# Another order of the steps of all engines in a four-layer graph network, with the clock-keeping products placed elsewhere

## The diff under test

Each engine's list of calls gets another order. No step is added, dropped or altered, and the number of clock-keeping products stays 12 calls of two products. On TensorE, three calls of `keep_clock` instead of two stand ahead of `neighbours(0)`, and the other three right behind it, ahead of `set_gram`, where they had stood further on. `hidden(0, 0)` and `gram(1)` go ahead of `neighbours(3)`. One `keep_clock_late(0, 0)` goes from the end to between `gather3(2)` and `down3(1, 0)`. On GpSimd `set_bn` goes behind three of the `add_eps`. The lists of ScalarE and VectorE are shown in part.

```diff
@@ -596,36 +596,36 @@
                 pe.matmul(banks[:, 1, 0, :], ones[:], ones[:], start=True, stop=True)
 
 
-            keep_clock(3, 0); keep_clock(3, 1); neighbours(0); set_gram(0); keep_clock(3, 2); set_w1(0)
-            set_gram_b(0); gram(0); neighbours(1); keep_clock(3, 3); keep_clock(3, 4); square_sums(0); neighbours(2)
-            neighbours(3); gram(1); set_prop(0); spread_rms(0); hidden(0, 0); gram(2); square_sums(1)
-            keep_clock(3, 5); gram(3); hidden(0, 1); square_sums(2); square_sums(3); hidden(1, 0); hidden(2, 0)
-            hidden(0, 2); spread_rms(1); hidden(0, 3); spread_rms(2); hidden(3, 0); spread_rms(3); hidden(1, 1)
-            hidden(2, 1); hidden(1, 2); down(0, 0); down(0, 1); hidden(3, 1); down(0, 2); down(0, 3); down(1, 0)
-            hidden(1, 3); hidden(2, 3); hidden(2, 2); hidden(3, 3); hidden(3, 2); down(1, 1); down(1, 2); down(1, 3)
-            x1_t(0); down(2, 0); down(2, 1); down(2, 2); down(3, 0); conv1(0); down(3, 1); down(3, 2); x1_t(1)
-            down(2, 3); messages(0); codes(0); codes(1); down(3, 3); odd_taps(0, 0); odd_taps(0, 1); conv1(1)
-            even_taps(0, 0); even_taps(0, 1); both_taps(0, 0); messages(1); x1_t(2); both_taps(0, 1); odd_taps(1, 0)
-            x1_t(3); odd_taps(1, 1); distances(0); distances(1); gate_x(0, Z_GATE); even_taps(1, 0); even_taps(1, 1)
-            conv1(2); gather(0); both_taps(1, 0); codes(2); codes(3); both_taps(1, 1); messages(2); gather(1)
-            hidden_n(0); conv1(3); gate_x(1, Z_GATE); gate_x(0, R_GATE); gate_nmp(0, R_GATE); gate_nmp(0, Z_GATE)
-            gate_conv(0, R_GATE); messages(3); gate_conv(0, Z_GATE); hidden_n(1); gate_nmp(0, N_GATE)
-            gate_conv(0, N_GATE); gate_x(1, R_GATE); gate_nmp(1, R_GATE); gate_conv(1, R_GATE); gate_nmp(1, Z_GATE)
-            gate_conv(1, Z_GATE); odd_taps(2, 0); spread_inverse(0); spread_inverse(1); odd_taps(2, 1); distances(2)
-            y1_t(0); gate_nmp(1, N_GATE); gate_conv(1, N_GATE); odd_taps(3, 0); odd_taps(3, 1); gather(2)
-            even_taps(2, 0); prop_in(0); even_taps(2, 1); both_taps(2, 0); y1_t(1); hidden_n(2); prop_in(1)
-            both_taps(2, 1); gate_x(2, R_GATE); hop(0, 1); distances(3); hop(1, 1); gate_nmp(2, R_GATE)
-            gate_conv(2, R_GATE); hop(0, 2); gate_x(2, Z_GATE); gate_nmp(2, Z_GATE); gate_conv(2, Z_GATE)
-            gate_nmp(2, N_GATE); hop(1, 2); gate_conv(2, N_GATE); hop(0, 3); hop(1, 3); even_taps(3, 0); gather(3)
-            spread_inverse(2); even_taps(3, 1); both_taps(3, 0); both_taps(3, 1); hidden_n(3); prop_in(2); y1_t(2)
-            gate_x(3, R_GATE); gate_nmp(3, R_GATE); gate_conv(3, R_GATE); gate_x(3, Z_GATE); gate_nmp(3, Z_GATE)
-            gate_conv(3, Z_GATE); gate_nmp(3, N_GATE); gate_conv(3, N_GATE); spread_inverse(3); hop(2, 1)
-            gather3(0); gather3(1); y1_t(3); hop(2, 2); prop_in(3); hop(2, 3); hop(3, 1); hidden3(0, 1)
-            hidden3(0, 0); hop(3, 2); down3(0, 0); hop(3, 3); down3(0, 1); hidden3(1, 0); gather3(2); hidden3(1, 1)
-            down3(1, 0); down3(1, 1); hidden3(2, 1); hidden3(2, 0); last_gather3(3, 0); last_gather3(3, 1)
-            down3(2, 0); down3(2, 1); last_hidden3(3, 0, 0); last_hidden3(3, 0, 1); last_hidden3(3, 1, 0)
-            last_down3(3, 0); last_hidden3(3, 1, 1); last_down3(3, 1); keep_clock_late(0, 0); keep_clock_late(0, 1)
-            keep_clock_late(0, 2); keep_clock_late(1, 0); keep_clock_late(1, 1); keep_clock_late(1, 2)
+            keep_clock(3, 0); keep_clock(3, 1); keep_clock(3, 2); neighbours(0); keep_clock(3, 3); keep_clock(3, 4)
+            keep_clock(3, 5); set_gram(0); set_w1(0); set_gram_b(0); gram(0); neighbours(1); square_sums(0)
+            neighbours(2); hidden(0, 0); gram(1); neighbours(3); set_prop(0); spread_rms(0); square_sums(1)
+            hidden(1, 0); gram(2); gram(3); hidden(0, 1); spread_rms(1); square_sums(2); hidden(0, 2); hidden(1, 1)
+            square_sums(3); down(0, 0); hidden(0, 3); hidden(1, 2); hidden(1, 3); down(0, 1); down(0, 2); down(0, 3)
+            spread_rms(2); down(1, 0); hidden(2, 0); spread_rms(3); down(1, 1); down(1, 2); hidden(2, 1); hidden(3, 1)
+            down(1, 3); hidden(3, 0); hidden(2, 3); hidden(2, 2); x1_t(0); hidden(3, 2); down(2, 0); down(2, 1)
+            hidden(3, 3); down(2, 2); conv1(0); down(3, 0); down(3, 1); down(2, 3); messages(0); down(3, 2)
+            down(3, 3); x1_t(1); odd_taps(0, 0); odd_taps(0, 1); conv1(1); codes(0); codes(1); even_taps(0, 0)
+            messages(1); x1_t(2); even_taps(0, 1); both_taps(0, 0); conv1(2); codes(2); both_taps(0, 1)
+            odd_taps(1, 0); distances(0); x1_t(3); messages(2); odd_taps(1, 1); gather(0); even_taps(1, 0)
+            both_taps(1, 0); distances(1); hidden_n(0); even_taps(1, 1); codes(3); distances(2); conv1(3)
+            odd_taps(2, 0); gather(1); both_taps(1, 1); gate_x(0, Z_GATE); gate_x(0, R_GATE); gate_nmp(0, Z_GATE)
+            gate_nmp(0, R_GATE); gate_conv(0, Z_GATE); gate_conv(0, R_GATE); gather(2); odd_taps(2, 1)
+            gate_nmp(0, N_GATE); gate_conv(0, N_GATE); gate_x(1, Z_GATE); spread_inverse(0); hidden_n(1)
+            even_taps(2, 0); messages(3); even_taps(2, 1); gate_x(1, R_GATE); both_taps(2, 0); hidden_n(2)
+            gate_nmp(1, Z_GATE); gate_conv(1, Z_GATE); gate_nmp(1, R_GATE); gate_conv(1, R_GATE); y1_t(0)
+            gate_x(2, R_GATE); prop_in(0); gate_nmp(1, N_GATE); both_taps(2, 1); hop(0, 1); gate_conv(1, N_GATE)
+            odd_taps(3, 0); spread_inverse(1); gate_x(2, Z_GATE); gate_nmp(2, R_GATE); gate_nmp(2, Z_GATE)
+            gate_conv(2, Z_GATE); odd_taps(3, 1); y1_t(1); gate_conv(2, R_GATE); prop_in(1); hop(0, 2); distances(3)
+            gate_nmp(2, N_GATE); gate_conv(2, N_GATE); even_taps(3, 0); hop(0, 3); spread_inverse(2); hop(1, 1)
+            gather(3); even_taps(3, 1); hop(1, 2); both_taps(3, 0); y1_t(2); hidden_n(3); both_taps(3, 1); hop(1, 3)
+            prop_in(2); gate_x(3, R_GATE); gate_x(3, Z_GATE); gate_nmp(3, R_GATE); gate_conv(3, R_GATE)
+            gate_nmp(3, Z_GATE); gate_conv(3, Z_GATE); gate_nmp(3, N_GATE); gate_conv(3, N_GATE); hop(2, 1)
+            spread_inverse(3); gather3(0); hop(2, 2); gather3(1); y1_t(3); hop(2, 3); hidden3(0, 0); prop_in(3)
+            hidden3(0, 1); hidden3(1, 1); hop(3, 1); down3(0, 0); hop(3, 2); down3(0, 1); hop(3, 3); hidden3(1, 0)
+            gather3(2); keep_clock_late(0, 0); down3(1, 0); down3(1, 1); hidden3(2, 0); hidden3(2, 1); down3(2, 0)
+            last_gather3(3, 0); last_gather3(3, 1); down3(2, 1); last_hidden3(3, 0, 0); last_hidden3(3, 0, 1)
+            last_hidden3(3, 1, 0); last_hidden3(3, 1, 1); last_down3(3, 0); last_down3(3, 1); keep_clock_late(1, 0)
+            keep_clock_late(1, 1); keep_clock_late(0, 1); keep_clock_late(0, 2); keep_clock_late(1, 2)
 
         @block.scalar
         def _(act):
@@ -850,27 +850,26 @@
...
-            high(0); set_gram(0); set_w1(0); full(0); high(1); full(1); high(2); high(3); full(2); full(3)
-            spread_rms(0); silu(0, 0); set_rows(0); set_conv1(0); silu(0, 1); row_sums(0); spread_rms(1)
...
+            high(0); set_gram(0); set_w1(0); full(0); high(1); full(1); high(2); high(3); full(2); spread_rms(0)
+            full(3); silu(0, 0); spread_rms(1); silu(0, 2); set_rows(0); silu(0, 1); silu(1, 0); set_conv1(0)
...
+            hidden3(1, 1); multiple(3, 0); apply2(2); hidden3(1, 0); agg3(2); hidden3(2, 0); apply2(3); hidden3(2, 1)
+            last_agg3(3, 0); last_agg3(3, 1); apply3(0); last_hidden3(3, 0, 0); last_hidden3(3, 0, 1)
+            last_hidden3(3, 1, 0); apply3(1); last_hidden3(3, 1, 1); apply3(2); last_apply3(3, 0); last_apply3(3, 1)
...
@@ -1258,37 +1257,36 @@
...
-            low(0); set_gram(0); set_gram_b(0); product(0); low(1); mean_square(0); set_prop(0); low(2); low(3)
-            set_prop_w(0); product(1); set_bn(0); normalise(0, 0); product(2); product(3); mean_square(1)
...
-            minus_mean(3, 1); leaky_relu(2); hop(3, 1); stats2(2); moments(2, 2); hop(3, 2); agg3(1)
-            minus_mean(2, 2); apply2(2); hop(3, 3); leaky_relu(3); residual3(0); stats3(0); stats2(3); moments(3, 2)
-            agg3(2); moments(0, 3); minus_mean(3, 2); apply2(3); residual3(1); stats3(1); moments(1, 3)
-            minus_mean(0, 3); apply3(0); last_agg3(3, 0); last_agg3(3, 1); residual3(2); stats3(2); minus_mean(1, 3)
-            apply3(1); last_residual3(3, 0); moments(2, 3); last_stats3(3, 0); last_moments3(3, 0)
-            last_residual3(3, 1); minus_mean(2, 3); last_stats3(3, 1); apply3(2); last_moments3(3, 1)
-            last_apply3(3, 0); last_minus_mean(3, 0); last_minus_mean(3, 1); last_apply3(3, 1)
+            low(0); set_gram(0); set_gram_b(0); product(0); low(1); mean_square(0); set_prop(0); product(1); low(2)
+            set_prop_w(0); low(3); mean_square(1); normalise(0, 0); product(2); product(3); normalise(0, 1); set_bn(0)
...
```

(83 more changed lines are left out.)

## The program it belongs to

```python
# x: 128 graphs x 128 nodes x 128 features; adj: 128 x 128 x 128, symmetric pattern
x = _layernorm(x + L0(x, adj))
x = _layernorm(x + L1(x, adj))
x = _layernorm(x + L2(x, adj))
x = _layernorm(x + L3(x, adj))

# L0: agg = eps * x + adj @ x
#     out = silu(rmsnorm(agg @ W1 + b1) * w) @ W2 + b2            (W1: 128 -> 512)
# L1: x_conv = relu(bn(conv17(relu(bn(conv1(x))))) + x)           (17 taps along the nodes)
#     s = x @ w_se.T + b_se;  A = exp(-|s_i - s_j|^2) * adj
#     x_nmp = A @ relu(x @ w_msg.T + b_msg)
#     GRU gates r, z, n of [x_conv, x_nmp] and x
# L2: h = x @ W.T;  P = adj / row sums
#     out = leaky_relu(c0*h + c1*P h + c2*P P h + c3*P P P h + b)
# L3: h = (1 + eps) * x + adj @ x
#     out = relu(h @ W1 + b1) @ W2 + b2                           (W1: 128 -> 256)
```

## The kernel as it stood

| what | us |
|---|---|
| time, median of 3 runs (172.9 to 173.3) | 173.28 |
| span of the profiled execution, slowest core (its own time isn't among the times) | 169.3 |
| spans of the 8 cores | 168.6 to 169.3 |
| TensorE (PE) matmuls busy | 163.7 (97%) |
| VectorE (DVE) busy | 125.9 (74%) |
| ScalarE (ACT) busy | 101.5 (60%) |
| GpSimd (POOL) busy | 69.0 (41%) |
| share of PE in the chain that ended last | 83% |
| granted clock of TensorE, all cores | 0.998 to 1.000 |

### One profiled run, no edit

How to read it: one execution, slowest core, us unless ns; L and a number is a source line. 1 busy time by engine, 2 the same in 40 slices (tenths; PEclk the granted TensorE clock), 3 DMA queues, 4 the chain that set the end, 5 groups by cost and what they waited for, 6 DMA issues and landing times.

```text
span 169.3 us, 3425 instructions; the slowest of 8 cores (168.6 to 169.3 us)
## 1 busy us (share of the span) xinstructions
PE 163.7 (97%) x1214; PEld 151.2 (89%) x1214; DVE 125.9 (74%) x372; ACT 101.5 (60%) x212; POOL 69.0 (41%) x71
## 2 busy tenths in 40 slices
PE   7898999999999999999999999999999998999992
PEld 7898888989999999999889999998999887898992
DVE  0267999998988976116397488573998889899892
ACT  3145759999884754573846640499213586945762
POOL 1265069991420620742003191212589234348231
DMA  6799922100000000000000000000000000000113
GB/s 152 189 290 329 278 95 66 54 12 0 0 4 0 0 4 2 0 4 0 0 0 0 4 2 0 4 0 2 2 4 0 0 0 0 4 0 0 60 70 124
DMA packets 5057, 7.42 MB, mean 44 GB/s; under 512 B 688, under 2 KB 2736, under 8 KB 5040
## 3 DMA queue, kind: packets, MB, share of 16 engines
q1 hardware_dynamic: 4320, 6.72, 13.2%
q10 hardware_dynamic: 720, 0.48, 1.0%
HBM read 6.15 MB, written 1.05 MB: 43 GB/s over the span
## 4 chain that ended last, share of the span: by engine, by line
PE 83%; DMA 5%; DVE 4%; ACT 3%; SPq 2%; issue 1%; POOL 1%; ACTq 0%; DVEq 0%
PE banks L225 17%; PE banks L226 16%; PE banks L227 16%; PE banks L231 12%; PE banks L338 9%; DMA work<-in_x 5%; PE banks L541 3%; PE banks L383 2%; PE banks L366 1%; PE banks L348 1%; PE banks L322 1%; ACT work L760 1%; SPq L252 1%; PE banks L315 1%; PE banks L475 1%; PE banks L482 1%
## 5 line engine op out<-in xcount | busy, mean ns | idle before, releaser
L1310 POOL TENSOR_TENSOR rstd<-ve,minus_half 128x4 f32<-128x4 f32 x15 | 16.0, 1069 | 26.4 <-DVE ve L922 26.0
L236 ACT ACTIVATE halves<-banks 128x512 fp32r<-128x512 f32 (+1 forms) x17 | 9.5, 572 | 12.6 <-PE banks L231 11.0
L338 PEld LDWEIGHTS banks<-w,work 128*128 128x128 f32 x128 | 15.2, 192 | 0.7 <-issue 0.2
L338 PE MATMUL banks<-w,work 128*128 128x128 f32 x128 | 15.7, 276 | 0.0
L225 PE MATMUL banks<-halves,wt_hi 128*128 128x512 f32 x36 | 14.7, 410 | 0.0
L227 PE MATMUL banks<-halves,wt_lo 128*128 128x512 f32 x36 | 14.1, 391 | 0.0
L226 PE MATMUL banks<-halves,wt_hi 128*128 128x512 f32 x36 | 14.0, 390 | 0.0
L1342 POOL TENSOR_TENSOR work<-work 128x512 f32<-128x512 f32 x4 | 5.1, 1283 | 21.3 <-ACT work L708 21.3
L231 PEld LDWEIGHTS banks<-work,factor_points 128*128 128x128 f32 x96 | 11.9, 191 | 1.8 <-DVE work L1079 0.9
L231 PE MATMUL banks<-work,factor_points 128*128 128x128 f32 x96 | 12.9, 279 | 0.5 <-ACT work L760 0.4
L1348 POOL TENSOR_TENSOR work<-work 128x512 f32<-128x512 f32 x4 | 5.1, 1282 | 17.6 <-ACT work L743 17.6
(11 more groups left out here) (215 smaller groups left out, 517.9 us busy)
## 6 DMA issues: line engine op xcount, KB each, us to landing
work<-in_at SPq DMA_DIRECT2D x4, 256.0 KB, 7.0
ad<-in_ad SPq DMA_DIRECT2D x4, 256.0 KB, 6.6
work<-in_x SPq DMA_DIRECT2D x3, 256.0 KB, 7.7
out<-work SPq DMA_DIRECT2D x3, 256.0 KB, 2.2
factor_points<-in_even_taps SPq DMA_DIRECT2D x1, 576.0 KB, 8.5
work<-in_odd_taps SPq DMA_DIRECT2D x1, 512.0 KB, 9.5
work<-in_products_ih SPq DMA_DIRECT2D x1, 384.0 KB, 9.1
w<-in_w SPq DMA_DIRECT2D x1, 256.0 KB, 8.8
```

The costliest lines, as they stand in the source:

```text
L236: return nc.scalar.activation(to, from_, ACT.Copy)
L338: last = pe.matmul(bank_b(k)[:, g, :], tile(("hn0", "hn1", "hn2", "hn3")[c], k)[:, g, :], w2[:, c, :], start=(c == 0 and g == 0), stop=(c ...
L1310: return Q.tensor_tensor(to, base, minus_half[:], ALU.pow)
```

## Measured

Run time went up by 4.7%.

The kernel after takes 181.2 us (median of 4 runs, 181.0 to 181.5), the kernel before 173.2 us beside it: 8.0 us more, a ratio of 1.0467 (95% interval 1.0452 to 1.0482). Executions in which some cores had a mean clock of 0.82 to 0.85 (191.5 us once for the kernel before, 189.2 and 189.6 us for the kernel after) are left out.

A forecast was written before the change was run, and what follows sets the result against it. The prediction took TensorE to bound the kernel, its matmuls filling nearly every microsecond at full clock. Its terms: 173.28 - 1.0 (start waits) - 0.5 (late waits) + 0.45 (late clock-keeping call) = 172.2 us, range 171.0 to 173.7 us.

The forecast's parts named there:

- The change takes no product away, so it can only remove waits of TensorE: Whole kernel: TensorE's matmuls fill nearly every microsecond, so the reordering can only remove its few waits; no size of its own.
- The forecast's way to the other side: From 30 to 40 us, earlier TensorE meets unready steps, loses 1.0 us gain plus 0.7 us: 174.4 us; chance of slower 0.21.
- The two waits of TensorE at the start: Gaps before the first Gram products (0.55 us) and fourth neighbour product (0.45 us), to be filled: 1.0 us gain at best.
- were to be paid later anyway: At the start, three clock-keeping calls moved ahead of the Gram products, 0.45 us each, were claimed to add no extra cost.
- 0.5 us of waits were to go: Fourth layer's entry, 140 to 150 us: half of 0.46 us without a matmul and as much again hidden by modelled ends.
- The late clock-keeping call: One call leaves the tail for a place ahead of layer four's second-group down products, costing up to 0.45 us.

## Looking back

### Why the prediction was wrong

The forecast was 172.2 us, 1.1 us faster, and 171.0 to 173.7 us as the range; it came out 8.0 us slower, at 181.2 us.

The main cause: VectorE and GpSimd meet more often in the new order, and a short VectorE instruction that begins just behind a GpSimd addition or multiplication lasts until that one ends. In the kernel after, the step that works out the shift of a layer norm, 128x4, takes 1.25 us where GpSimd began a 1.29 us addition 0.06 us ahead of it; in the kernel before it takes 0.14 us there (and 0.94 us at its one meeting of this kind). VectorE with the same 372 instructions is busy 133.6 us instead of 125.9 us, and TensorE waits for it. With waits added on GpSimd alone (and one of its norms two places earlier), so that its larger steps begin behind those of VectorE, the kernel after took 173.7 us instead of 181.1 us, and VectorE was busy 127.7 us: 7.4 of the 10.2 us that the two kernels lie apart on that chip. With 12 unread GpSimd additions behind the norms of the kernel before, that one went from 170.9 to 176.6 us. Many of the meetings come of the dependence itself: VectorE's shift step and GpSimd's next step in line can both become ready when GpSimd's norm ends, and in four of the 12 long VectorE instructions of one core GpSimd came first by 0.06 to 0.07 us.

The Trainium skill, page "SBUF — State Buffer", section "Who interferes with whom", names such a cause: VectorE and GpSimd share a pair of SBUF ports, a VectorE instruction contends for it if it is in a 2-port mode, or if it has two SBUF inputs while the GpSimd instruction reads SBUF, and whoever issues first has it for the whole instruction. The traces agree for most pairs: the shift step has two inputs from SBUF and ends with the GpSimd addition, while six normalisations that take one input from PSUM took 4.04 us, 0.67 us each, beside three GpSimd additions in the kernel before. They do not agree for all: late in the kernel before a shift step began 0.07 us behind a GpSimd norm of 128x2 that took 0.70 us and reads SBUF too, and it took 0.15 us all the same. That it is this pair of ports, and not something else that the two engines share, no run here shows.

Point by point:

- "The change takes no product away, so it can only remove waits of TensorE": this is the step that failed. Reordering leaves the work of TensorE alone, but not the duration of VectorE's instructions, which was 7.7 us longer in all, nor the waits, which it can add as well as remove. The forecast's way to the other side (VectorE and ScalarE nearly full from 30 to 40 us, so that TensorE meets steps that aren't ready) had one right engine and the right place: a hidden product at 40 us waits 2.1 us for VectorE, where 0.7 us of new waits were allowed in all. ScalarE was busy only 3.9 of those 10 us. The whole of that rival was 1.1 us over the kernel before, against 8.0 measured, and its cause, a TensorE that arrives earlier, is not what made VectorE late.
- The two waits of TensorE at the start, 0.55 us for a load and 0.45 us for GpSimd, were to be covered by other products, for a gain of 1.0 us. Both went, and the gain did not come. The forecast counted three more clock-keeping calls ahead of the product that waited for the load; they are four, and three of them take 1.3 us together, against the 0.55 us of that wait. That product begins at 9.4 to 10.8 us over the cores instead of 7.8 to 8.8 us, and what VectorE makes of the Gram products is later with it. Moving these calls alone made the kernel before 1.1 us slower, and moving them back made the kernel after 1.0 us faster. That they "were to be paid later anyway" was right for TensorE and wrong for VectorE behind it.
- Late in the span, at the entry of the fourth layer, 0.5 us of waits were to go. Instead PE's busy time from 140 to 150 us fell from 9.54 to 8.33 us of 10; a new wait of 1.1 us there stands behind a VectorE scaling that took 1.56 us beside a GpSimd multiplication, and it was gone, with the same scaling at 0.60 us, when GpSimd's waits were added.
- The forecast has no term for the clock; it was full in the kernel before. It was granted at half (1.2 GHz) for 3.4 us behind the wait of 2.1 us. With ten unread products in that gap it stayed full, and the kernel took 179.65 us instead of 181.1 (on a chip that took 170.84 us for the kernel before, against 170.89 us where the 181.1 was measured): 1.5 us of the loss, a consequence of the wait and no cause of its own. A further stretch at 0.81, of 4.2 us in the slowest core and 15.2 us in four others, cost nothing that can be seen: on another chip it didn't appear, and the span was 179.5 against 179.4 us.
- The late clock-keeping call, put at up to 0.45 us, stands in the trace with 0.37 us from its start to the next product's (162.71 to 163.08 us); what it costs in time was not measured alone.

What stays open: with GpSimd's waits and the calls of the start put back, the kernel takes 173.15 us, still 2.3 us more than the one before (170.9 us). That is the share of the new order itself and of the meetings that are left (VectorE's busy time is 2 us over the kernel before); it was not taken apart. Of the 10.2 us the waits are thus 7.4, the calls of the start 0.55 on top of them, and 2.3 us have no cause shown.

### What to carry to other kernels

When steps are reordered on engines that share something, the durations in the old trace are no longer those of the new order: lay VectorE's and GpSimd's rows beside each other, and look for short VectorE instructions that end with the GpSimd instruction ahead of them. A GpSimd step with slack that becomes ready together with a critical VectorE step is better made to wait for it; here such waits, with one norm moved, gave back 7.4 us. Filler for the clock is free only where nothing that another busy engine needs stands behind it.

### What the runs showed of the hardware

- A VectorE instruction of 128x4 that takes 0.14 us became one of 1.0 to 1.25 us behind a GpSimd addition or multiplication that began 0.06 to 0.07 us earlier, and ended about 0.02 us after it. VectorE's large splits hold GpSimd up in turn: two additions of 1.28 us each took 4.09 us together beside the tap weights' split.
- A held instruction counts as busy and not as waiting: VectorE's 372 instructions went from 125.9 to 133.6 us of busy time.
- Not every GpSimd instruction holds VectorE's step: behind a norm of 128x2 that had begun 0.07 us earlier and took 0.70 us, it took 0.15 us.
- The same wait of 2.2 us brought the fall of the clock on some cores and not on others of one execution (core 1 with 0.990 and a span of 178.3 us, core 0 with 1.000 and 177.2 us), so its cost differs from core to core.
- The first 28 recorded matmuls, the same in both kernels, took 5.00 us in the slowest core of before and 6.32 us in that of after, and 5.0 to 6.3 us over the cores of either: the slower stretch of the start lasts for a different time in each core.
